# A gather-and-segment-sum layer: VectorE's gate moved by two gathers, K made by pairs ahead of the edge loop and most of Q inside it

## The chip, the cores and the metric

One core of a Trainium2 chip runs the whole program. The metric is the device time of one execution in microseconds. Five engines work at once, each through its own list of instructions: TensorE (PE, its weight loads are PEld), VectorE (DVE), ScalarE (ACT), GpSimd (POOL) and SyncE (SP), which here only issues transfers. They wait for each other by semaphores.

## The reference

A graph layer on 6250 nodes with 256 features and 106250 edges, sorted by their target node:

```python
h = jnp.maximum(_layernorm(x), 0.0)
eq = h @ Wq + bq
ek = h @ Wk + bk
e = edge_attr @ We + be
m = jax.nn.relu(eq[dst] + ek[src] + e)
ft = jax.ops.segment_sum(m, dst, num_segments=6250)
out = x + ft @ Wr + br
```

## The kernel before

Products are made in float32 precision out of three: each operand is split into a rounded high part and the rest, and high x high, high x low and low x high are added (`split_product`).

**The node stage** makes two tables in DRAM, `k_table` (`ek`) and `q_table` (`eq`, as a high and a low part). It goes over 52 blocks of 128 nodes. For a block, ScalarE applies the layernorm and the relu (`make_h`, hn), TensorE turns it (`turn_h`), ScalarE and VectorE split it (`h_hi`, `h_lo`), TensorE multiplies with Wk and Wq side by side, 512 columns (`node_product`), VectorE adds the biases (`add_bias`), ScalarE and GpSimd split the Q half (`round_q`, `make_q_lo`), and SyncE stores both (`store_tables`). The row statistics (VectorE, bn_stats), and the variances, scales and shifts that GpSimd makes from them in three parts of the blocks, run ahead of it. Beside it VectorE works out which 48 nodes each group of edges can touch, its window (`dst_groups`, a table of ranges that goes to DRAM and back, `widest_span`, `window_starts`), and clears ft, which lies where x was.

**The edge loop** takes 208 groups of 512 edges, four to a body, 52 bodies. n is the group, u its place in the body. For a group, GpSimd issues four gathers of 128 rows of `k_table` (`gather`, L511), SyncE loads 512 KB of edge features (`load_edge`), the edges' places in the window (`load_row`) and 48 rows of the two Q parts (`load_window`). ScalarE and VectorE split the edge features (`edge_high`, `edge_low`), ScalarE makes a one-hot matrix (`make_pick`), TensorE multiplies the edges with We and adds the Q row of each edge by the one-hot (`edge_product`, 28 matmuls), VectorE adds the gathered K rows (`add_rows`, L853), ScalarE and VectorE make the high and low part of the relu (`message_high`, `message_low`), VectorE makes the one-hot for the sum (`make_send`), TensorE sums into the window (`window_sum`), ScalarE takes it out (`take_sum`), TensorE turns it, VectorE adds it to ft (`add_sum`). Once a body, a block of 128 nodes that no later edge touches is finished: `ft_high`, `ft_low`, `emit` (the product with Wr), `finish`, and a store. Three blocks are left for the end.

Each engine's order is written out in its `steps`. Edge features, gathered rows and windows have four buffers, messages and products two. A gather of group n + 4 waits for the add of group n. The first lines of `add_rows` are the ones that matter below:

```python
if not (last and u + LEAD >= UNROLL + 1):
    dve.wait_ge(s_wrote, TILES * (n + LEAD))
after(dve, s_prod, n)
dve.wait_ge(s_rows[slot], 16 * TILES * (body + 1))
```

`s_wrote` counts the gathers whose descriptors GpSimd has written; `s_prod` the edge products; `s_rows` the landed gathers. With TILES 4 and LEAD 2 the add for group n waits, beside its operands, until gather 4n + 7 (counted from 0) is written: the whole of the group after it.

## Time and profile before

| | us |
|---|---|
| median of 3 runs | 1207.78 |
| lowest and highest | 1205.33, 1208.57 |
| the profiled execution, its own time | 1209.95 |
| its span (first to last instruction) | 1208.1 |

| engine | busy us | share of the span | instructions |
|---|---|---|---|
| PE | 1124.0 | 93% | 8760 |
| DVE | 948.3 | 78% | 1361 |
| ACT | 858.8 | 71% | 1467 |
| POOL | 865.7 | 72% | 935 |

A busy share is an average over stages and includes the modelled ends of pipelined matmuls, so it doesn't say by itself which engine bounds. What does is the chain of work that ended last, and within a stage the idle time ahead of an engine's instructions and what ended it. Times in the rows below are from the start of the span.

### The profile page before, as it was taken

What the parts mean: (1) busy time and instruction counts of PE and PEld (TensorE: products, weight loads), DVE (VectorE), ACT (ScalarE), POOL (GpSimd) and SP (SyncE); (2) the same over time, 40 slices, a digit from 0 to 9 for tenths busy, and PEclk for the clock granted to TensorE, in tenths of its full rate; (3) what the DMA queues carried; (4) which work ended last, traced back from release to release, by engine and by line L of the source; (5) the groups of instructions that cost most, each with busy time, mean ns of one, the idle gap of its engine ahead of it and who ended that gap; (6) DMA issues with size and microseconds to landing.
All of it is one profiled execution on the core that took longest, in us unless ns stands there. A gap on an engine that the chain in (4) does not pass through costs nothing.

```text
span 1208.1 us, 33452 instructions
## 1 busy us (share of the span) xinstructions
PE 1124.0 (93%) x8760; PEld 1068.4 (88%) x8760; DVE 948.3 (78%) x1361; ACT 858.8 (71%) x1467; POOL 865.7 (72%) x935
## 2 busy tenths in 40 slices
PE   1998799999999999999999999999999999999997
PEld 1776789999999999999999999999999999999996
DVE  6888488787888787878787878888787878787874
ACT  2766577777777777777777777777777777777772
POOL 4544777777777777777777777777777777777771
PEclk9999899999999999999999999999999999999997
DMA  8878877888888888888888888888888888888871
GB/s 269 272 246 294 246 245 248 265 253 263 250 263 254 255 259 261 254 258 254 264 251 261 256 257 262 254 262 251 267 247 271 243 270 249 264 250 263 254 216 48
DMA packets 166437, 304.11 MB, mean 252 GB/s; under 512 B 30533, under 2 KB 112710, under 8 KB 166422
## 3 DMA queue, kind: packets, MB, share of 16 engines
q1 hardware_dynamic: 126486, 194.84, 48.3%
q0 software_dynamic: 39936, 109.11, 32.7%
q8 instruction: 5, 0.08, 0.0%
q14 instruction: 10, 0.08, 0.0%
HBM read 275.96 MB, written 27.87 MB: 251 GB/s over the span
## 4 chain that ended last, share of the span: by engine, by line
POOL 50%; issue 31%; PE 13%; DVE 3%; DMA 1%; ACT 1%; POOLq 1%; DVEq 0%; SPq 0%; ACTq 0%
POOL k_rows L511 49%; PE p_sum L955 5%; PE p_edge L955 4%; PE p_sum L1033 1%; PE p_turn L964 1%; DVE stats L697 1%; PE p_turn L955 1%; PE p_edge L1010 1%; DVE m_lo L860 1%; DMA k_rows<-k_table,idx 0%; DMA pre<-in_dst_groups 0%; POOLq L519 0%; PE p_turn L1041 0%; DVE p_edge L853 0%; PE p_turn L1020 0%
## 5 line engine op out<-in xcount | busy, mean ns | idle before, releaser
L511 POOL DMA_INDIRECT k_rows<-k_table,idx x832 | 808.5, 972 | 256.0 <-issue 244.4
L955 PE MATMUL p_edge<-we_hi,edge_hi 128*128 128x256 f32 x1664 | 482.0, 290 | 48.1 <-DVE m_lo L860 38.5
L955 PE MATMUL p_edge<-we_lo,edge_hi 128*128 128x256 f32 x1664 | 465.7, 280 | 0.0
L955 PE MATMUL p_edge<-we_hi,edge_lo 128*128 128x256 f32 x1664 | 465.3, 280 | 0.0
L853 DVE TENSOR_TENSOR p_edge<-p_edge,k_rows 128x1024 f32<-128x1024 f32 x208 | 256.4, 1233 | 220.7 <-DMA k_rows<-k_table,idx 219.6
L955 PEld LDWEIGHTS p_edge<-we_hi,edge_hi 128*128 128x128 f32 x1664 | 314.7, 189 | 66.1 <-issue 59.4
L623 ACT ACTIVATE m_hi<-p_edge 128x1024 fp32r<-128x1024 f32 x208 | 213.7, 1027 | 196.5 <-DVE p_edge L853 196.5
L955 PEld LDWEIGHTS p_edge<-we_lo,edge_hi 128*128 128x128 f32 x1664 | 315.5, 190 | 0.0
L955 PEld LDWEIGHTS p_edge<-we_hi,edge_lo 128*128 128x128 f32 x1664 | 313.4, 188 | 0.0
L833 DVE TENSOR_TENSOR edge_lo<-edge,edge_hi 128x1024 fp32r<-128x1024 f32 x208 | 253.4, 1219 | 0.9 <-ACT edge_hi L602 0.9
L860 DVE SCALAR_TENSOR_TENSOR m_lo<-p_edge,m_hi 128x1024 fp32r<-128x1024 f32 x208 | 253.3, 1218 | 0.9 <-ACT m_hi L623 0.9
L1010 PE MATMUL p_edge<-q_win,pick 96*128 96x256 f32 x832 | 236.2, 284 | 0.0
L602 ACT ACTIVATE edge_hi<-edge 128x1024 fp32r<-128x1024 f32 x208 | 220.5, 1061 | 5.4 <-PE p_edge L1010 5.4
L1033 PE MATMUL p_sum<-m_hi,send 128*128 128x256 f32 x832 | 208.7, 283 | 0.3 <-ACT sum_rows L630 0.3
L1033 PE MATMUL p_sum<-m_lo,send 128*128 128x256 f32 x832 | 208.7, 283 | 0.0
L1033 PEld LDWEIGHTS p_sum<-m_hi,send 128*128 128x128 f32 x832 | 157.7, 190 | 0.6 <-issue 0.6
L1033 PEld LDWEIGHTS p_sum<-m_lo,send 128*128 128x128 f32 x832 | 157.5, 189 | 0.0
L1010 PEld LDWEIGHTS p_edge<-q_win,pick 96*128 96x128 f32 x832 | 156.3, 188 | 0.0
L612 ACT ACTIVATE rel_g<-rel_row,lane_node 96x512 int16<-96x512 int16 x208 | 147.3, 708 | 3.2 <-DMA rel_row<-rel_table 3.1
L615 ACT ACTIVATE pick<-rel_g 96x512 fp32r<-96x512 int16 x208 | 131.5, 632 | 6.6
L630 ACT ACTIVATE sum_rows<-p_sum 128x256 f32<-128x256 f32 x208 | 79.7, 383 | 67.0 <-PE p_sum L1033 66.6
L1020 PE MATMUL p_turn<-ident,sum_rows 128*128 128x128 f32 x416 | 80.0, 274 | 2.9 <-DVE ft L876 2.5
(103 smaller groups left out, 967.4 us busy)
## 6 DMA issues: line engine op xcount, KB each, us to landing
edge<-in_edges SPq DMA_DIRECT2D x208, 512.0 KB
rel_row<-rel_table SPq DMA_DIRECT2D x208, 96.0 KB
q_win<-q_table SPq DMA_DIRECT2D x416, 48.0 KB
q_table<-m_hi SPq DMA_DIRECT2D x52, 256.0 KB, 2.3
k_rows<-k_table,idx POOLq DMA_INDIRECT x832
pre<-in_x SPq DMA_DIRECT2D x55, 128.0 KB, 2.9
out_rows<-pre SPq DMA_DIRECT2D x55, 128.0 KB, 1.7
ft<-in_x SPq DMA_DIRECT2D x4, 1664.0 KB, 10.7
```

Of the source, the lines that this page charges most:

```text
L511: nc.gpsimd.indirect_dma_start(out=k_rows[:, slot, j, :], out_offset=None, in_=k_table, in_offset=bass.IndirectOffsetOnAxis(ap=idx[:, slot ...
L602: nc.scalar.activation(edge_hi[:, slot % 2], edge[:, slot], ACT.Copy).then_inc(s_ehi, 1)
L612: nc.scalar.activation(gap[:], rel_row[:, slot, :], ACT.Abs, scale=-1.0, bias=lane_node[:, bass.ds(ps, 1)]).then_inc(s_gap, 1)
L615: nc.scalar.activation(pick[:, slot % 2, :], gap[:], ACT.Relu, bias=1.0, scale=-1.0)\
L623: nc.scalar.activation(m_hi[:, slot % 2, :], p_edge[:, slot % 2, :], ACT.Relu).then_inc(s_mhi, 1)
L833: nc.vector.tensor_tensor(edge_lo[:, slot % 2], edge[:, slot], edge_hi[:, slot % 2].bitcast(F32), ALU.subtract).then_inc(s_elo, 1)
L853: nc.vector.tensor_tensor(p_edge[:, slot % 2, :], p_edge[:, slot % 2, :], k_rows[:, slot].rearrange("p t d -> p (t d)"), ALU.add).then_inc ...
L860: nc.vector.scalar_tensor_tensor(m_lo[:, slot % 2, :], p_edge[:, slot % 2, :], 0.0, m_hi[:, slot % 2, :].bitcast(F32), ALU.max, ALU.subtract)\
L955: ins = nc.tensor.matmul(target, a(h), b[:, h, :], start=(start and h == 0 and n == 0), stop=(stop and h == HALVES - 1 and n == 2))
L1010: ins = nc.tensor.matmul(target, pick[:, slot % 2, tile], q_win[:, slot, :], start=False, stop=True)
L1020: ins = nc.tensor.transpose(p_turn[:, 0, h * LANES:(h + 1) * LANES], sum_rows[:, slot % 2, h * LANES:(h + 1) * LANES], ident[:])
L1033: ins = nc.tensor.matmul(p_sum[:, 0, 0:D], send[:, slot % 2, j, :], m[:, slot % 2, j * D:(j + 1) * D], start=(j == 0 and m is m_hi), stop= ...
```

## The change

The description of the change compares it with a version that isn't shown here, in which the gate of `add_rows` stood four gathers later. Against the kernel before, which is the one measured here:

- **The gate.** LEAD now counts gathers, not groups: the add for group n waits until gather 4n + 5 is written, two fewer than before.
- **The node stage makes K alone**, for 50 blocks, two at a time (`turn_h`, `h_hi`, `h_lo`, `k_product`, `copy_k`, `store_k` of a pair i). bk goes to the Q side, where all three biases are added up, and reaches the edge product as two further rows of the one-hot product (98 rows for 96). Q is made there for the first two pairs only (`first_q_product`). x comes in six parts, the first of four blocks. The loops of this stage are written out. The work on the nodes of the groups stands between pairs 9 and 22. GpSimd clears ft.
- **The other 46 blocks of Q are made in the edge loop**, one a body: x is loaded once more (`load_next_x`), and `next_h`, `turn_next_h`, `next_h_high`, `next_h_low`, `next_q_product`, `next_q_high`, `next_q_low`, `store_next_q` stand between the steps of the four groups. SyncE loads a window only once the Q rows for it are stored.
- **Finishing a block** moves: `ft_high` from the third group of a body to the second, `ft_low` from the fourth to the third, behind `message_low` and `finish`. br is one product of 128 rows (two are not zero) in place of two products of one row.
- **The one-hot for the sum** has 48 columns, not 128, and the sum 48 rows. GpSimd starts to gather before it reads the number of passes. TensorE's loop holds two bodies.

```diff
-NORM_STARTS = (0, BLOCKS // 4, BLOCKS // 2, BLOCKS)
...
+NODE_BLOCKS = 50
+NODE_PAIRS = NODE_BLOCKS // 2
+FIRST_PAIRS = 2
+PAIR_ORDER = tuple(range(FIRST_PAIRS, NODE_PAIRS)) + tuple(range(FIRST_PAIRS))
+BLOCK_ORDER = tuple(2 * v + i for v in PAIR_ORDER for i in range(2))
+NORM_PARTS = ((4, 8), (8, 16), (16, 28), (28, 40), (40, NODE_BLOCKS), (0, 4))
+NORM_ENDS = tuple(sum(e - s for s, e in NORM_PARTS[:c + 1]) for c in range(len(NORM_PARTS)))
 NRING = 4
...
+FIRST_Q = NRING
+Q_BODIES = NODE_BLOCKS - FIRST_Q
...
+STATS_AHEAD = 12
+STATS_PER_PAIR = (4, 4, 4) + (3,) * 22
 LEAD = 2
...
+            load_x(0)
+            load_x(1)
             sp.dma_start(dst_g[:], dst_groups.rearrange("(p c) e -> p c e", c=CHUNKS)).then_inc(s_dst, 16)
...
+            for i in range(NODE_PAIRS):
+                store_k(i)
+                if i == 13:
+                    sp.wait_ge(s_prep, 4)
+                    sp.dma_start(range_table[0].rearrange("(p c) -> p c", c=CHUNKS), low_g[:]).then_inc(s_range, 16)
+                    sp.dma_start(range_table[1].rearrange("(p c) -> p c", c=CHUNKS), top_g[:]).then_inc(s_range, 16)
...
+                if i == 15:
+                    sp.wait_ge(s_range, 32)
+                    sp.dma_start(ranges[:], range_table.unsqueeze(0).to_broadcast([LANES, 2, GROUPS]))\
+                        .then_inc(s_ranges, 16)
...
+            sp.wait_ge(s_qfirst, 16 * FIRST_Q)
             for u in range(UNROLL):
                 load_window(0, u)
+            sp.wait_ge(s_hn, NODE_BLOCKS)
+            load_next_x(0)
...
+            def loads(it):
+                if not isinstance(it, int):
+                    sp.wait_ge(s_qnext, (it - 2) * 16)
+                elif it > 2:
+                    sp.wait_ge(s_qnext, (min(it, Q_BODIES + 2) - 2) * 16)
+                for u in range(UNROLL):
+                    if u == 1 and (not isinstance(it, int) or it > 1):
+                        store_next_q(it - 2)
+                    load_edge(it, u)
+                    load_row(it, u)
+                    load_window(it, u)
+                    if u == 2 and (not isinstance(it, int) or it < Q_BODIES):
+                        load_next_x(it)
+                    if u == 3:
+                        if not isinstance(it, int) or it > 1:
+                            store_out(it - 2)
+                        load_out_x(it - 1)
+
...
-            def make_q_lo(b, u):
-
-                after(pool, s_qhi, b)
-                stored(pool, s_qstore, b, u)
-                nc.gpsimd.tensor_tensor(q_parts[:, u, 1], kq[:, u, D:2 * D], q_parts[:, u, 0].bitcast(F32),
-                                        ALU.subtract).then_inc(s_qlo, 1)
...
+            for part in range(len(NORM_PARTS)):
+                variance(part)
+                scale_and_shift(part)
...
+            clear_blocks = [slice(c * BLOCKS // CLEARS, (c + 1) * BLOCKS // CLEARS) for c in range(CLEARS)]
+            ready_at = [max([BLOCK_ORDER.index(b) + 1 for b in range(c.start, min(c.stop, NODE_BLOCKS))], default=0)
+                        for c in clear_blocks]
+            for c in sorted(range(CLEARS), key=lambda c: ready_at[c]):
+
+                pool.wait_ge(s_hn, ready_at[c])
+                nc.gpsimd.memset(x_all[:, clear_blocks[c], :], 0.0).then_inc(s_cleared, 1)
...
             for u in range(UNROLL):
+                if u == 2:
+                    pool.wait_ge(s_blo, 1)
+                if u == 3:
+                    pool.wait_ge(s_esplit, 2)
+                    pool.wait_ge(s_rsplit, 2)
                 gather(0, u)
+            bodies = passes_of(pool)
...
-            def round_q(b, u):
-
-                after(act, s_kq, b)
-                stored(act, s_qstore, b, u)
-                nc.scalar.activation(q_parts[:, u, 0], kq[:, u, D:2 * D], ACT.Copy).then_inc(s_qhi, 1)
...
+            def make_h(i):
+
+                b = 2 * PAIR_ORDER[i]
+                starts = [s for s, _ in NORM_PARTS]
+                if b in starts:
+                    act.wait_ge(s_shift, starts.index(b) + 1)
+                after(act, s_hT, i - 2)
+                for j in range(2):
+                    nc.scalar.activation(hn[:, (2 * i + j) % NRING, :], x_all[:, b + j, :], ACT.Relu,
+                                         bias=shift[:, b + j:b + j + 1], scale=rstd[:, b + j:b + j + 1])\
+                        .then_inc(s_hn, 1)
...
+            def copy_k(i):
+
+                after(act, s_kp, i)
+                k_stored(act, i - NRING)
+                nc.scalar.activation(k_out[:, i % NRING, :], p_sum[:, i % 2, :], ACT.Copy).then_inc(s_kcopy, 1)
...
+            make_h(0)
+            for i in range(NODE_PAIRS):
+                if i + 1 < NODE_PAIRS:
+                    make_h(i + 1)
+                h_hi(i)
+                if i > 0:
+                    copy_k(i - 1)
...
             def ft_high(it):
 
                 block_cols = bass.ds(out_block(it) * LANES, LANES)
-                after(act, s_ft, it * UNROLL - 1)
+                after(act, s_ft, it * UNROLL - 2)
...
+            def next_h(it):
+
+                after(act, s_hqT, it - 1)
+                act.wait_ge(s_xq, (it + 1) * 16)
+                act.sem_inc(s_go_act, 1)
+                nc.scalar.activation(hq, xq, ACT.Relu, bias=shift[:, bass.ds(it + FIRST_Q, 1)],
+                                     scale=rstd[:, bass.ds(it + FIRST_Q, 1)]).then_inc(s_hq, 1)
...
+                    if u == 0 and q:
+                        next_h(it)
+                    if u == 1 and q:
+                        next_h_high(it)
+                    if u == 3 and q:
+                        next_q_high(it)
                     message_high(it, u)
...
-                    if u == 2:
+                    if u == 1:
                         ft_high(it)
...
-            def add_bias(b, u):
-
-                after(dve, s_kqp, b)
-                stored(dve, s_kstore, b, u)
-                after(dve, s_qlo, b - NRING)
-                nc.vector.tensor_tensor(kq[:, u, :], p_sum[:, u % 2, :], bias[:], ALU.add).then_inc(s_kq, 1)
...
+            for i in range(NODE_PAIRS):
+                h_lo(i)
...
+                for k in range(ready, min(ready + STATS_PER_PAIR[i], NODE_BLOCKS)):
+                    row_statistics(k)
+                ready += STATS_PER_PAIR[i]
...
             def add_rows(it, u, last=False):
                 body, slot, n, _, _ = visit(it, u)
 
-                if not (last and u + LEAD >= UNROLL + 1):
-                    dve.wait_ge(s_wrote, TILES * (n + LEAD))
+                if not (last and u + 1 >= UNROLL):
+                    dve.wait_ge(s_wrote, TILES * (n + 1) + LEAD)
...
             def ft_low(it):
 
                 block_cols = bass.ds(out_block(it) * LANES, LANES)
-                after(dve, s_ft, it * UNROLL)
+                after(dve, s_ft, it * UNROLL - 1)
...
+            def next_h_low(it):
+
+                after(dve, s_hqhi, it)
+                after(dve, s_qnp, it - 1)
+                nc.vector.tensor_tensor(hT_lo[:, 1, :], p_next, hT_hi[:, 1, :].bitcast(F32), ALU.subtract)\
+                    .then_inc(s_hqlo, 1)
+
+            def next_q_low(it):
+
+                after(dve, s_qnhi, it)
+                nc.vector.tensor_tensor(q_next[:, 1, :], p_next, q_next[:, 0, :].bitcast(F32), ALU.subtract)\
+                    .then_inc(s_qnlo, 1)
...
+            def steps(it, first=False, last=False, q=False):
                 for u in range(UNROLL):
                     if not (first and u < 3):
                         w0 = window_of(it, u - 3)
+                    if u == 2:
+                        after(dve, s_fhi, it)
                     if u == 3:
-                        after(dve, s_fhi, it)
-                    if u == 0:
-                        after(dve, s_flo, it - 1)
+                        after(dve, s_flo, it)
                     add_rows(it, u, last)
                     make_send(it, u)
                     if not (first and u < 3):
                         add_sum(it, u - 3, w0)
                     if not (last and u + 2 >= UNROLL):
                         edge_low(it, u + 2)
-                    if u == 3:
+                    message_low(it, u)
+                    if u == 1 and q:
+                        next_h_low(it)
+                    if u == 3 and q:
+                        next_q_low(it)
+                    if u == 2:
+                        if not first:
+                            finish(it - 1)
                         ft_low(it)
...
-                        finish(it - 1)
...
+            def k_product(i):
+
+                after(pe, s_hhi, i)
+                after(pe, s_hlo, i)
+                after(pe, s_kcopy, i - 2)
+                for j in range(2):
+                    u = (2 * i + j) % NRING
+                    ins = split_product(p_sum[:, i % 2, j * D:(j + 1) * D], turned(hT_hi, u), turned(hT_lo, u),
+                                        wk_hi, wk_lo)
+                ins.then_inc(s_kp, 1)
...
             def out_product(target, u):
 
-                for n, b in enumerate((br_hi, br_lo)):
-                    nc.tensor.matmul(target, ones[:], b[:], start=(n == 0), stop=False)
-                return split_product(target, lambda h: hT_hi[:, u, h * LANES:(h + 1) * LANES],
-                                     lambda h: hT_lo[:, u, h * LANES:(h + 1) * LANES], wr_hi, wr_lo, start=False)
+                nc.tensor.matmul(target, bias_lanes[:], br_rows[:], start=True, stop=False)
+                return split_product(target, turned(hT_hi, u), turned(hT_lo, u), wr_hi, wr_lo, start=False)
...
+            def next_q_product(it):
+
+                after(pe, s_hqhi, it)
+                after(pe, s_hqlo, it)
+                split_product(p_next, turned(hT_hi, 1), turned(hT_lo, 1), wq_hi, wq_lo).then_inc(s_qnp, 1)
...
+                    if u == 0 and q:
+                        turn_next_h(it)
+                    if u == 2 and q:
+                        next_q_product(it)
                     if u == 0 and not first:
                         emit(it - 1)
 
```

The order of the built program shows three places. First VectorE, from the third to the fourth group of a loop body (u = 2, 3). p_edge is the group's product, ft the node sums, pre the finished block. Before:

```order
L853 TENSOR_TENSOR p_edge<-p_edge,k_rows 128x1024 [waits k_rows_gathered_2,edge_product_done,gather_descriptors_written]
...
L833 TENSOR_TENSOR edge_lo<-edge,edge_hi 128x1024 [waits edge_hi_ready]
L860 SCALAR_TENSOR_TENSOR m_lo<-p_edge,m_hi 128x1024 [waits m_hi_ready]
...
L850 ISA [waits ft_hi_ready]
L853 TENSOR_TENSOR p_edge<-p_edge,k_rows 128x1024 [waits k_rows_gathered_3,edge_product_done,gather_descriptors_written]
...
L833 TENSOR_TENSOR edge_lo<-edge,edge_hi 128x1024 [waits edge_hi_ready]
L883 ISA [waits out_product_done,ft_added]
L883 TENSOR_TENSOR hT_lo<-ft,hT_hi 128x256
L860 SCALAR_TENSOR_TENSOR m_lo<-p_edge,m_hi 128x1024 [waits m_hi_ready]
```

And after, the third group:

```order
L954 ISA [waits ft_hi_ready]
L957 TENSOR_TENSOR p_edge<-p_edge,k_rows 128x1024 [waits k_rows_gathered_2,edge_product_done,gather_descriptors_written]
...
L937 TENSOR_TENSOR edge_lo<-edge,edge_hi 128x1024 [waits edge_hi_ready]
L964 SCALAR_TENSOR_TENSOR m_lo<-p_edge,m_hi 128x1024 [waits m_hi_ready]
...
L998 TENSOR_TENSOR pre<-p_turn,pre 128x256 [waits out_stored]
L987 ISA [waits out_product_done,ft_added]
L987 TENSOR_TENSOR hT_lo<-ft,hT_hi 128x256
```

The finished block's add and ft_low stand behind this group's m_lo now (they were in the second and the fourth group), and this group waits for ft_high. The waits of the add are by the same three semaphores; only the count of the last differs. Second ScalarE in the node stage, before (two blocks; k_rows and m_hi stand for buffers that share their memory):

```order
L541 ACTIVATE hn<-ft,norm 128x256 [waits h_transposed]
L548 ACTIVATE hT_hi<-p_turn 128x256 [waits kq_product_done,h_transposed]
L554 ACTIVATE m_hi<-k_rows 128x256 [waits q_table_stored_0,kq_ready]
L541 ACTIVATE hn<-ft,norm 128x256 [waits h_transposed]
L548 ACTIVATE hT_hi<-p_turn 128x256 [waits kq_product_done,h_transposed]
L554 ACTIVATE m_hi<-k_rows 128x256 [waits q_table_stored_1,kq_ready]
```

And after (two pairs, four blocks):

```order
L637 ACTIVATE hn<-ft,norm 128x256 [waits h_transposed]
L637 ACTIVATE hn<-ft,norm 128x256
L645 ACTIVATE hT_hi<-p_turn 128x512 [waits k_product_done,h_transposed]
L651 ACTIVATE k_rows<-p_sum 128x512 [waits k_table_stored_1,k_product_done]
L637 ACTIVATE hn<-ft,norm 128x256 [waits h_transposed]
L637 ACTIVATE hn<-ft,norm 128x256
L645 ACTIVATE hT_hi<-p_turn 128x512 [waits k_product_done,h_transposed]
L651 ACTIVATE k_rows<-p_sum 128x512 [waits k_table_stored_2,k_product_done]
```

The pass that rounded Q is gone; ScalarE now takes K out of the product, 512 columns at a time. Third GpSimd between the node stage and the first gathers, before (the last of the Q low parts, then the gathers):

```order
L482 TENSOR_TENSOR m_hi<-k_rows,m_hi 128x256 [waits q_table_stored_3,q_hi_ready]
...
L275 TENSOR_LOAD more_passes [waits window_table_ready]
L275 ISA x2
L511 DMA k_rows<-k_table,idx 128x256 [waits k_table_stored_3,k_table_stored_2,idx_ready,k_table_stored_1,q_lo_ready,k_table_stored_0]
L511 DMA k_rows<-k_table,idx 128x256 x3
L511 DMA k_rows<-k_table,idx 128x256 [waits idx_ready]
```

And after:

```order
L557 TENSOR_SCALAR norm<-norm 128x4 [waits layernorm_step]
L583 MEMSET ft 128x1280 [waits hn_ready] x3
...
L583 MEMSET ft 128x1280 [waits hn_ready]
L595 DMA k_rows<-k_table,idx 128x256 [waits k_table_stored_0,idx_ready,k_table_stored_3,k_table_stored_1,k_table_stored_2]
...
L595 DMA k_rows<-k_table,idx 128x256 [waits bias_lo_ready,idx_ready]
...
L595 DMA k_rows<-k_table,idx 128x256 [waits idx_ready,edge_weights_split,output_weights_split]
L595 DMA k_rows<-k_table,idx 128x256 x3
L312 TENSOR_LOAD more_passes [waits window_table_ready]
```

The Q parts no longer stand ahead of the gathers, the clearing of ft does, and the third and fourth group's gathers wait for the weights whose raw copies lie in their buffers.

## Rows read from the trace of the kernel before

**Rows 1.** The page, chain of work that ended last, by engine

```profile
POOL 50%; issue 31%; PE 13%; DVE 3%; DMA 1%; ACT 1%; POOLq 1%; DVEq 0%; SPq 0%; ACTq 0%
```

**Rows 2.** Groups: line engine op, out<-in, count | busy, mean ns | idle before, releaser

```profile
L511 POOL DMA_INDIRECT k_rows<-k_table,idx x832 | 808.5, 972 | 256.0 <-issue 244.4
```

**Rows 3.** Timeline of POOL: start us, us, engine, line, op [idle before <-releaser]

```profile
121.08 1.20 POOL L511 DMA_INDIRECT k_rows<-k_table,idx  x1 [2.83 <-issue]
...
498.12 1.17 POOL L511 DMA_INDIRECT k_rows<-k_table,idx  x1 [0.30 <-issue]
499.60 0.95 POOL L511 DMA_INDIRECT k_rows<-k_table,idx  x1 [0.30 <-issue]
500.85 0.95 POOL L511 DMA_INDIRECT k_rows<-k_table,idx  x1 [0.30 <-issue]
502.10 0.97 POOL L511 DMA_INDIRECT k_rows<-k_table,idx  x1 [0.30 <-issue]
...
1181.84 0.94 POOL L511 DMA_INDIRECT k_rows<-k_table,idx  x1 [0.30 <-issue]
```

**Rows 4.** Timeline of DVE over the same gathers

```profile
496.92 1.22 DVE L833 TENSOR_TENSOR edge_lo<-edge,edge_hi 128x1024 fp32r<-128x1024 f32 x1
498.06 0.42 DVE L883 TENSOR_TENSOR hT_lo<-ft,hT_hi 128x256 fp32r<-128x256 f32 x1
...
500.77 1.23 DVE L853 TENSOR_TENSOR p_edge<-p_edge,k_rows 128x1024 f32<-128x1024 f32 x1 [1.16 <-DMA k_rows<-k_table,idx]
...
502.34 1.22 DVE L833 TENSOR_TENSOR edge_lo<-edge,edge_hi 128x1024 fp32r<-128x1024 f32 x1
```

**Rows 5.** Timelines of DVE and POOL at two long gathers

```profile
132.48 1.22 DVE L833 TENSOR_TENSOR edge_lo<-edge,edge_hi 128x1024 fp32r<-128x1024 f32 x1
...
132.60 1.93 POOL L511 DMA_INDIRECT k_rows<-k_table,idx  x1 [0.30 <-issue]
...
201.78 1.21 DVE L833 TENSOR_TENSOR edge_lo<-edge,edge_hi 128x1024 fp32r<-128x1024 f32 x1
...
202.54 1.26 POOL L511 DMA_INDIRECT k_rows<-k_table,idx  x1 [0.30 <-issue]
```

**Rows 6.** DMA issues: out<-in engine op, count, KB each, median us to landing

```profile
pre<-in_x SPq DMA_DIRECT2D x55, 128.0 KB, 2.9
out_rows<-pre SPq DMA_DIRECT2D x55, 128.0 KB, 1.7
...
k_table<-k_rows SPq DMA_DIRECT2D x52, 128.0 KB, 2.7
...
ranges<-range_table SPq DMA_DIRECT2D x1, 208.0 KB, 7.0
```

**Rows 7.** Node stage: timeline rows, then a group and one line's row

```profile
5.31 1.22 DVE L688 TENSOR_REDUCE top_g<-pre 104x2 f32<-104x1024 int32 x1 [5.19 <-DMA pre<-in_dst_groups]
...
11.59 4.34 DVE L697 BATCH_NORM_STATS2 stats<-ft 128x6 f32<-128x256 f32 x13
...
21.49 1.58 ACT L541 ACTIVATE hn<-ft,norm 128x256 f32<-128x256 f32 x3 [2.09 <-POOL norm L476]
...
117.98 0.33 SPq L322 DMA_DIRECT2D k_table<-k_rows  x1
...
L541 ACT ACTIVATE hn<-ft,norm 128x256 f32<-128x256 f32 (+1 forms) x52 | 30.6, 593 | 3.1 <-POOL norm L476 2.1 <-issue 0.9
...
L580 ACT ACTIVATE we_hi<-k_rows x1: 615/615/615, 49.5 to 49.5; 128x512 fp32r<-128x512 f32 x1
```

**Rows 8.** Busy us of 400:800 (PE, PEld, DVE, ACT, POOL, clock, DMA, GB/s); PE timeline

```profile
400.00:800.00 400.00, 387.38 (x3153) 375.12 (x3152) 322.33 (x434) 299.28 (x492) 304.03 (x316) 1.00 0.84 258
...
520.07 0.35 PE L955 MATMUL p_edge<-we_hi,edge_hi 128*128 128x256 f32 x1 [0.65 <-DVE m_lo L860]
...
520.95 0.28 PE L955 MATMUL p_edge<-we_hi,edge_hi 128*128 128x256 f32 x1
```

**Rows 9.** Timeline of DVE, the add for the last group

```profile
1187.51 1.23 DVE L853 TENSOR_TENSOR p_edge<-p_edge,k_rows 128x1024 f32<-128x1024 f32 x1 [1.15 <-ACT hT_hi L639]
```

More of the change, by code:

```diff
@@ L408, in loads @@
                     if u == 3:
-                        if not first:
-                            store_out(it - 2)
+                        store_out(it - 2)
                         load_out_x(it - 1)
-            loads(1, first=True)
-            with sp.Fori(2, bodies) as it:
+            for it in (1, 2):
                 loads(it)
+            with sp.Fori(3, Q_BODIES) as it:
+                loads(it)
+            for it in (Q_BODIES, Q_BODIES + 1):
+                loads(it)
+            sp.wait_ge(s_qnext, Q_BODIES * 16)
+            with sp.Fori(Q_BODIES + 2, bodies) as it:
+                later_loads(it)
             store_out(bodies - 2)
@@ L504, in gather @@
+            for v in range(NODE_PAIRS - NRING, NODE_PAIRS):
+                k_stored(pool, v)
             def gather(it, u):
@@ L583, in _ @@
[L583 to L588 removed]
+            act.dma_start(w_raw[:, :, 0:D], Wk.rearrange("(h p) n -> p h n", p=LANES)).then_inc(s_wk, 16)
+            act.wait_ge(s_const, 3)
+            nc.scalar.activation(table_of[:], ident[:, 0:1], ACT.Sqrt).then_inc(s_table, 1)
@@ L663, in _ @@
                 make_pick(0, u)
-            steps(0, first=True)
-            with act.Fori(1, bodies - 1) as it:
+            steps(0, first=True, q=True)
+            with act.Fori(1, Q_BODIES) as it:
+                steps(it, q=True)
+            with act.Fori(Q_BODIES, bodies - 1) as it:
                 steps(it)
@@ L929, in _ @@
             for u in range(UNROLL - 3, UNROLL):
[L930 to L933 removed]
+                add_sum(bodies - 1, u, window_of(bodies - 1, u))
             finish(bodies - 1)
@@ L977, in _ @@
-            pe.wait_ge(s_const, 3)
-            def node_step(t, u, last=False):
-                if not (last and u + 2 >= NRING):
-                    turn_h(NRING * t + u + 2, (u + 2) % NRING)
-                node_product(NRING * t + u, u)
-            turn_h(0, 0)
-            turn_h(1, 1)
-            pe.wait_ge(s_wsplit, 3)
-            for u in range(NRING):
-                node_step(0, u)
-            with pe.Fori(1, TURNS - 1) as it:
-                for u in range(NRING):
-                    node_step(it, u)
@@ L996, in edge_product @@
+            pe.wait_ge(s_const, 3)
+            turn_h(0)
+            pe.wait_ge(s_klow, 1)
+            for i in range(NODE_PAIRS):
+                if i + 1 < NODE_PAIRS:
+                    turn_h(i + 1)
+                k_product(i)
+            pe.wait_ge(s_blo, 1)
+            for v in range(FIRST_PAIRS):
+                first_q_product(v)
             def edge_product(it, u):
```

549 lines of the change are left out of this document (294 added, 255 removed).

## The prediction

> **What bounds the kernel now.** I read the chain of work that ended last first: it is GpSimd's gathers and the fixed step between them, 50% and 31% of the span, and PE's whole share is 13% [rows 1]. TensorE's 93% busy is therefore not the bound by itself. The groups of instructions then say how long the gathers are: 832 of them, 972 ns mean, with 256 us of idle ahead of them, of which 244 are "issue", that is, nothing that the profile shows is waited for [rows 2]. So GpSimd never waits for a buffer. The timeline gives the pace: the first gather starts at 121.08, the last ends at 1181.84 + 0.94 = 1182.78 [rows 3]. The span is thus three terms: 121.1 before the first gather, 1061.7 for 832 gathers, 25.3 behind the last.
>
> An undisturbed gather takes 0.95 and the next starts 0.30 later, a pace of 1.25 [rows 3]; 832 of these are 1040. The other 22 us are gathers that took longer, and the timeline of VectorE beside them says which: the gather at 498.12 took 1.17, and VectorE's hT_lo<-ft ran from 498.06 to 498.48 [rows 3, 4]. At 132.60 one took 1.93, while edge_lo ran from 132.48 to 133.70; at 202.54 one took 1.26, while edge_lo ended at 202.99 [rows 5]. In all three the gather ended 0.81 to 0.83 after the VectorE instruction did. Both instructions read two operands from SBUF. The add into p_edge (500.77 to 502.00) reads one from PSUM, and the gather that starts under it, at 500.85, takes its 0.95 [rows 3, 4]. I read this as: a gather that is starting while VectorE holds a two-SBUF-operand instruction waits until that ends.
> The Trainium skill says as much on the page "SBUF — State Buffer", section "SBUF: two separate sides": a shared port pair is locked for the whole instruction, by a VectorE instruction with two SBUF inputs against a GpSimd instruction that reads SBUF, and the other side fully blocks. The trace agrees, with the 1.93. By that rule alone one could not tell how often it happens here; that depends on the phase, which follows.
>
> **What the gate does.** Before its add for group n VectorE waits for gather 4n+7 to be written; so the add starts just behind a gather's end (500.77 after 499.60 + 0.95 = 500.55), edge_lo comes 1.57 later, at 502.34, when the gather of 502.10 has begun, and costs next to nothing: that gather takes 0.97 [rows 3, 4]. The wait is not a lack of data: it sets the phase. At the start of the loop, where the add was not at its usual place, three gathers took 1.9 (one is shown).
>
> **Part 1, the gate two gathers sooner.** The new wait is for gather 4n+5. Two gathers are the same phase, so if this wait still ends last, nothing is lost. But the rows of group n, whose last gather is 4n+3, must by then have landed: only 2 x 1.25 = 2.5 us after the gather ended, against 5.0 before. The trace has no landing time for a gather. The nearest rows are transfers of the same size, 128 KB: 1.7 us from issue to landing for the output, 2.7 for the K table, 2.9 for x [rows 6]. These medians lie on both sides of 2.5, and the queues are not idle (DMA share 0.84 in the loop [rows 8]). So in part of the groups landing will end last, the add comes x late, and edge_lo ends x late into the next gather, which loses about x (rule above, up to 1 us). A gather that loses x also delays the gate of the next group by x, so a steady lateness x costs about x/2 per group. Lower end: 0, landing always within 2.5. Upper end: landing at 2.9 plus half a microsecond of queueing, x = 0.9, 0.45 per group, 208 x 0.45 = 94 us. I take 0.11 per group, 23 us, near the 2.7 row (x = 0.2, half of it 0.1).
>
> **Part 2, less work before the first gather.** Before, 52 node blocks make K and Q one block at a time between the first hn at 21.49 and the last K store at 117.98; the first gather follows 3.1 later [rows 7, 3]. After, the first x to arrive is 4 blocks ahead of the node lists instead of 13 behind them. The lists' 416 KB were there at 5.31; I take that for the 512 KB of x. Four statistics take 4/13 of 4.34 = 1.3 [rows 7]; from the last of 13 statistics, 11.59 + 4.34 = 15.93, to the first hn were 5.6. First hn at 5.3 + 1.3 + 5.6 = 12.2.
> Then 25 pairs, of K alone. ScalarE has two hn (593 ns each, some 0.5 from start to start) and two 128x512 passes (615 ns for we_hi, some 0.52 from start to start) [rows 7]: 2.05 per pair. TensorE has 12 matmuls at 0.12 (six matmuls and the pick product from 520.07 to 520.95 [rows 8]) and four turns, 1.7. But K's copy waits for the chain high part, low part (0.6 each), product 1.5 and three handovers, 2.6 after the high part, with two pairs in flight; I take 2.3 per pair, 57.5. On top: the early pairs wait for layernorm parts that GpSimd makes one after the other (5.6 each, as above; about 5 in sum); VectorE's four passes over the node lists, now inside the loop (1.22 [rows 7], one of them 2.5; 4 of some 6 not hidden); and the ranges, which go to DRAM and back between pairs 13 and 16: the load alone took 7.0 [rows 6], of which one pair hides under 2. I take 6. Sum 12.2 + 57.5 + 5 + 4 + 6 = 84.7, store 0.4 and landing 2.7 [rows 6], and 3 for what the unrolled stage waits at its start and seams: first gather at about 91, range 84 to 102. Gain 30 (19 to 37). Clearing ft moves to GpSimd and is hidden there; the last of it waits for the last hn, some 5 us ahead of the last store.
>
> **Part 3, Q moves into the loop.** In 46 of 52 bodies ScalarE gets three passes (0.59, 0.36 and 0.42 by the passes of the same shapes in the node stage), VectorE two of 0.42, TensorE 6 matmuls and 2 turns, 0.85, less one bias product, 0.12. Nothing of this has two SBUF operands. The gate leaves VectorE 1.1 to 1.2 idle per group (1.16 at 500.77 [rows 4]), which takes 0.42; ScalarE waits as long for the add. TensorE is the tight one: 12.6 us idle in 400 [rows 8], 0.64 of a body of 20.3, and its 0.65 waits for m_lo [rows 8] show that it follows VectorE. If all idle is really free the body just fits; if not, TensorE's body is 20.4 against GpSimd's 20.0 and the loop keeps its old pace. The extra 384 KB per body (q_table out, x in) raise the loop's traffic of 258 GB/s [rows 8] by 19, 7%, which only feeds part 1's lateness.
> ft_low moves from the fourth group to behind the third group's m_lo. It will start some 4.2 behind the add's start (edge_lo ends 2.8 behind it [rows 4], then m_lo and the finished block's add), three gathers and 0.4 on, where a gather has already begun; the 0.22 per body that it costs now (1.17 for 0.95) goes: 52 x 0.22 = 11 gained, inside the 22 above.
>
> **Part 4, the start and the end.** The first add needs q windows that are stored only after K is done; I put it some 4 us behind its gate, so for ten groups or more the phase is not set: 5 to 8 us, against about 3 now; I take 7. Behind the last gather: the add for the group before last no longer waits for it (2 gathers, 2.5 us), and the last add waited 1.15 for ft_hi [rows 9], made a group sooner now. I take 3 gained of 25.3.
>
> **Sum.** Loop 832 x 1.25 = 1040, plus 23, plus 7 = 1070, against 1061.7: +8. Before it -30, behind it -3. Together -25 on the profiled 1209.95 (span 1208.1): 1185. That execution lies 2.2 above the median 1207.78, so **1183 us** by the median.
>
> **Rivals.** (a) The phase holds: landing is always within 2.5 us. For it: the 1.7 row, and a new issue order may put the 512 KB edge loads away from the gathers that matter. Loop 1040 + 7, so -15 -30 -3 = -48: 1160. (b) Slower: landing ends last nearly everywhere. For it: the 2.9 row, share 0.84 before the extra 7%. It decides from the point where the loss per group passes 0.25 us: 1047 + 52 = 1099, +37 -30 -3 = +4, the bound of what a measurement here tells from no change (0.3%, 3.6 us). At 0.35 per group, 73 us, the time is 1233. Against it: the half that the gate gives back. (c) TensorE becomes the bound: a body of 20.4, 52 of them 1061, no change in the loop: -33, 1175; it lies inside the forecast's band. (d) The sooner gate does nothing because another wait takes its place, ft_hi at the third group, which now comes from the second; it would lose phase once a body, up to 0.9 x 52 / 2 = 23 us, which is the forecast over again.
>
> **Chances.** Forecast (1170 to 1204, with c and d) 0.50; (a), below 1170, 0.22; (b), above 1211, 0.19; between, within 0.3%, 0.09. Faster 0.72, same 0.09, slower 0.19. The range goes from 1157 (a with the best start) to 1220 (b at 0.29 per group).
>
> **What would show it.** First gather near 91 (over 102 breaks part 2). Gathers' mean: 0.95 is (a), 0.98 the forecast, over 1.03 is (b). VectorE's add must start in some groups 0.1 to 1 us off a gather's end, with a gather of 1.1 to 1.9 behind it; if all adds sit on a gather's end and no gather is long, part 1 is wrong. If GpSimd waits for p_edge or idx, TensorE is the bound, and c holds.

## The result and the profile after

The changed kernel takes 1241.87 us (median of 10 runs, 1238.14 to 1252.68), the kernel before 1208.17 beside it: a ratio of 1.0298, 95% interval 1.0265 to 1.033. It is slower by 3%, where faster was forecast. The profiled execution took 1242.94, its span 1240.8.

The chain of work that ended last has less of GpSimd and its issue step than before [rows 1], more of TensorE (23%, 13% before), and 12% of DMA, nearly all of it the transfers of gathered rows. The groups of instructions say where the time is: a gather takes 1055 ns in the mean, 972 before [rows 2]. First the chain by engine, then two groups (count | busy, mean ns | idle before, and what ended it):

```profile
POOL 32%; PE 23%; issue 23%; DMA 12%; DVE 5%; ACT 1%; DVEq 1%; POOLq 1%; SPq 1%; ACTq 0%
```

```profile
L595 POOL DMA_INDIRECT k_rows<-k_table,idx x832 | 878.1, 1055 | 260.5 <-issue 248.0 <-ACT idx L678 10.7 <-DVE p_edge L957 1.8
...
L957 DVE TENSOR_TENSOR p_edge<-p_edge,k_rows 128x1024 f32<-128x1024 f32 x208 | 256.3, 1232 | 247.9 <-DMA k_rows<-k_table,idx 217.0 <-PE p_edge L1149 13.2 <-ACT hT_hi L723 12.9
```

GpSimd still waits for little but its own issue step (248.0 of 260.5), so the span is again three terms. The timeline of GpSimd gives them, and shows two long gathers:

```profile
89.75 1.22 POOL L595 DMA_INDIRECT k_rows<-k_table,idx  x1 [6.94 <-issue]
...
499.59 1.48 POOL L595 DMA_INDIRECT k_rows<-k_table,idx  x1 [0.30 <-issue]
501.38 0.95 POOL L595 DMA_INDIRECT k_rows<-k_table,idx  x1 [0.30 <-issue]
...
512.84 0.94 POOL L595 DMA_INDIRECT k_rows<-k_table,idx  x1 [0.30 <-issue]
514.09 0.95 POOL L595 DMA_INDIRECT k_rows<-k_table,idx  x1 [0.30 <-issue]
515.34 0.95 POOL L595 DMA_INDIRECT k_rows<-k_table,idx  x1 [0.30 <-issue]
516.60 1.36 POOL L595 DMA_INDIRECT k_rows<-k_table,idx  x1 [0.30 <-issue]
...
1220.43 0.95 POOL L595 DMA_INDIRECT k_rows<-k_table,idx  x1 [0.31 <-issue]
```

| us of the profiled execution | before | after |
|---|---|---|
| before the first gather | 121.1 | 89.75 |
| first gather to the end of the last | 1061.7 | 1131.6 |
| behind it | 25.3 | 19.4 |

The loop is 70 us longer, more than the 37 gained on its two sides. VectorE beside those gathers:

```profile
499.03 1.22 DVE L937 TENSOR_TENSOR edge_lo<-edge,edge_hi 128x1024 fp32r<-128x1024 f32 x1
...
514.35 1.23 DVE L957 TENSOR_TENSOR p_edge<-p_edge,k_rows 128x1024 f32<-128x1024 f32 x1 [2.53 <-DMA k_rows<-k_table,idx]
...
515.92 1.22 DVE L937 TENSOR_TENSOR edge_lo<-edge,edge_hi 128x1024 fp32r<-128x1024 f32 x1
```

The add at 514.35 starts 0.57 after the end of a gather (512.84 + 0.94 = 513.78), not 0.22 as in [rows 3, 4]; before, 190 of 200 adds start within 0.25 of the end of their gate's gather. So edge_lo, 1.57 behind it, covers the start of the gather at 516.60, which takes 1.36 and ends 0.82 after edge_lo (517.96 against 517.14). The gather at 499.59 ended 0.82 after its edge_lo too (501.07 against 500.25). I went through both timelines for all gathers from the second body on: 159 that began under an edge_lo lost 85.4 us together, 21 that began under a send lost 2.4. That is all but 1 us of what gathers lose there; in the kernel before they lose 20. Of 200 adds only 37 start within 0.25 us of the end of gather 4n + 5, on which the gate waits; the mean distance is 1.21.

### The profile page after: what moved, and what is told of

It reads as the page before. It is cut to its first block, busy times and chain, and to the rows that moved or that the text cites. A ratio compares the mean times of both kernels' runs of the same rounds, so it can differ in the third digit from the quotient of the medians.

```text
span 1240.8 us, 33568 instructions
## 1 busy us (share of the span) xinstructions
PE 1115.8 (90%) x9081; PEld 1081.4 (87%) x9081; DVE 936.2 (75%) x1359; ACT 886.4 (71%) x1558; POOL 915.1 (74%) x934
## 4 chain that ended last, share of the span: by engine, by line
POOL 32%; PE 23%; issue 23%; DMA 12%; DVE 5%; ACT 1%; DVEq 1%; POOLq 1%; SPq 1%; ACTq 0%
POOL k_rows L595 32%; PE p_edge L1084 12%; DMA k_rows<-k_table,idx 11%; PE p_sum L1172 4%; PE p_sum L1084 3%; PE p_edge L1149 2%; DVE m_lo L964 2%; DVE edge_lo L937 1%; DVE p_edge L957 1%; PE p_turn L1100 1%; DMA ft<-in_x 1%; DVEq L970 1%; DVE send L945 1%; PE p_turn L1159 1%; ACT hn L637 0%
## 5 line engine op out<-in xcount | busy, mean ns | idle before, releaser
L595 POOL DMA_INDIRECT k_rows<-k_table,idx x832 | 878.1, 1055 | 260.5 <-issue 248.0
L957 DVE TENSOR_TENSOR p_edge<-p_edge,k_rows 128x1024 f32<-128x1024 f32 x208 | 256.3, 1232 | 247.9 <-DMA k_rows<-k_table,idx 217.0
L1149 PE MATMUL p_edge<-q_win,pick 98*128 98x256 f32 x832 | 236.8, 285 | 0.0
L1172 PE MATMUL p_sum<-m_hi,send 128*48 128x256 f32 x832 | 205.0, 280 | 0.3 <-ACT sum_rows L714 0.3
L1172 PE MATMUL p_sum<-m_lo,send 128*48 128x256 f32 x832 | 204.5, 280 | 0.0
L1149 PEld LDWEIGHTS p_edge<-q_win,pick 98*128 98x128 f32 x832 | 157.4, 189 | 0.0
L714 ACT ACTIVATE sum_rows<-p_sum 48x256 f32<-48x256 f32 x208 | 77.4, 372 | 75.9 <-PE p_sum L1172 75.2
L1172 PEld LDWEIGHTS p_sum<-m_hi,send 128*48 128x48 f32 x832 | 101.7, 122 | 0.6 <-issue 0.5
L1172 PEld LDWEIGHTS p_sum<-m_lo,send 128*48 128x48 f32 x832 | 101.2, 122 | 0.1
```

The lines of the kernel that those rows point to most:

```text
L595: nc.gpsimd.indirect_dma_start(out=k_rows[:, slot, j, :], out_offset=None, in_=k_table, in_offset=bass.IndirectOffsetOnAxis(ap=idx[:, slot ...
L957: nc.vector.tensor_tensor(p_edge[:, slot % 2, :], p_edge[:, slot % 2, :], k_rows[:, slot].rearrange("p t d -> p (t d)"), ALU.add).then_inc ...
L1149: ins = nc.tensor.matmul(target, pick[:, slot % 2, tile], q_win[:, slot, :], start=False, stop=True)
L1172: ins = nc.tensor.matmul(p_sum[0:WIN, 0, 0:D], send[:, slot % 2, j, :], m[:, slot % 2, j * D:(j + 1) * D], start=(j == 0 and m is m_hi), s ...
```

## The experiments

The theory: the rows of a group have not landed when the sooner gate opens, so landing sets the start of the adds, the adds lose their place between the gathers, and edge_lo then holds gathers back. The main rival: the Q work in the loop (instructions and transfers) costs the time, whatever the gate. The distances of adds below are all worked out as above, from the starts of adds and the ends of gathers in the two timelines, groups 4 to 203.

**The gate put back, all else as changed** (`after_gate7`):

```diff
-                    dve.wait_ge(s_wrote, TILES * (n + 1) + LEAD)
+                    dve.wait_ge(s_wrote, TILES * (n + 1) + 4)
```

> The changed kernel with the add's gate back at gather 4n+7, as in the kernel before; all else changed stays. Theory (the sooner gate lets the landing of the rows end last, the adds lose their phase, and edge_lo then holds back gathers): gathers' mean back at 0.95 to 0.98 us, loop 1045 to 1062 us against 1131.6, first gather still near 90, time 1155 to 1175 us. Rival (the Q work and its traffic in the loop cost the time, whatever the gate): the loop stays above 1110, time above 1220 us.

Measured 1159.74 us, ratio to the kernel before 0.9634 (0.9614 to 0.9654); loop 1048.2, first gather 90.43, behind the last 19.2. A row of the groups, then GpSimd and VectorE beside each other, then the busy time of the engines between 400 and 800 us (PE, PEld, DVE, ACT, POOL, clock, DMA share, GB/s):

```profile
L595 POOL DMA_INDIRECT k_rows<-k_table,idx x832 | 794.9, 955 | 260.4 <-issue 257.9
```

```profile
501.01 0.94 POOL L595 DMA_INDIRECT k_rows<-k_table,idx  x1 [0.30 <-issue]
...
503.52 0.95 POOL L595 DMA_INDIRECT k_rows<-k_table,idx  x1 [0.30 <-issue]
504.77 0.95 POOL L595 DMA_INDIRECT k_rows<-k_table,idx  x1 [0.30 <-issue]
```

```profile
501.99 1.23 DVE L957 TENSOR_TENSOR p_edge<-p_edge,k_rows 128x1024 f32<-128x1024 f32 x1 [0.30 <-DMA k_rows<-k_table,idx]
...
503.56 1.22 DVE L937 TENSOR_TENSOR edge_lo<-edge,edge_hi 128x1024 fp32r<-128x1024 f32 x1
```

```profile
400.00:800.00 400.00, 397.26 (x3332) 392.73 (x3332) 339.46 (x480) 322.26 (x559) 302.71 (x320) 1.00 0.90 281
```

The add starts 0.04 behind a gather's end (501.95), edge_lo 0.04 behind a gather's start, and ends at 504.78, as the next gather begins: none of these gathers loses anything. Nor does edge_lo, which takes its 1.22 although the gather of 503.52 runs: the hold is one-sided here. The gate alone is 83 us of the changed kernel's loop, and the Q work costs the loop next to nothing once the gate is right (all gathers together lose 8 us, 22 before): it runs more instructions of every engine per microsecond than before [rows 8] at a shorter pace. The rival falls. TensorE has 2.7 us idle in 400, so it only just fits.

**The same gate in the kernel before** (`before_gate5`), nothing else changed:

```diff
-                    dve.wait_ge(s_wrote, TILES * (n + LEAD))
+                    dve.wait_ge(s_wrote, TILES * (n + 1) + 2)
```

> The kernel before with only its gate moved to gather 4n+5. Theory (the gate alone loses the phase): gathers' mean 1.03 to 1.07 us, loop 1110 to 1140 against 1061.7, time 1255 to 1290 us. Rival (the Q work in the loop is the cause): time 1200 to 1215 us, gathers' mean 0.97.

```profile
L511 POOL DMA_INDIRECT k_rows<-k_table,idx x832 | 848.1, 1019 | 256.1 <-issue 228.0
```

Measured 1246.46, ratio 1.0343 (1.0324 to 1.0362), loop 1101.3. The gate alone makes the kernel before slower, by the mechanism of the theory, but by less than I expected, in the gathers' mean too: 40 us in the loop, not the changed kernel's 83. The mean distance of an add from gather 4n + 5 is 0.69 here and 1.21 there; why, the next-but-one experiment asks.

**The lock taken away** (`before_gate5_psum`): the same, with edge_lo's second operand read from a PSUM bank that the loop doesn't use. It needs a free bank, which the changed kernel doesn't have, so it was not tried there.

```diff
-                nc.vector.tensor_tensor(edge_lo[:, slot % 2], edge[:, slot], edge_hi[:, slot % 2].bitcast(F32),
-                                        ALU.subtract).then_inc(s_elo, 1)
+                nc.vector.tensor_tensor(edge_lo[:, slot % 2], edge[:, slot],
+                                        p_sum[:, 1, :].unsqueeze(1).to_broadcast([LANES, HALVES, GROUP]), ALU.is_gt).then_inc(s_elo, 1)
```

> As the kernel before with the gate at 4n+5, but edge_lo reads its second operand from a PSUM bank that nothing else uses in the loop (a comparison with what lies there, in place of the low part, so the sums are others). Theory (gathers are held back by instructions with two SBUF operands): the adds stay off the gathers' ends, yet nearly all gathers take 0.95 us, mean 0.95 to 0.98, loop 1042 to 1062, time 1185 to 1210 us. Rival (late adds cost the time by themselves, through buffers or the engines behind them): time as with the gate alone, above 1250 us.

```profile
L511 POOL DMA_INDIRECT k_rows<-k_table,idx x832 | 794.7, 955 | 256.3 <-issue 232.5
```

```profile
504.99 0.94 POOL L511 DMA_INDIRECT k_rows<-k_table,idx  x1 [0.30 <-issue]
506.23 0.95 POOL L511 DMA_INDIRECT k_rows<-k_table,idx  x1 [0.30 <-issue]
```

```profile
505.54 1.22 DVE L833 TENSOR_TENSOR edge_lo<-edge,p_sum 128x1024 fp32r<-128x1024 f32 x1 [0.70 <-issue]
```

Measured 1196.45, ratio 0.9933 (0.991 to 0.9956), loop 1048.0, 53 us less than with the same gate and two SBUF operands. edge_lo takes the same 1.22 and covers the start of the gather at 506.23, which takes its 0.95. None of the 202 gathers that began under an edge_lo (from the second body on) took over 0.98. The operation differs as well, a comparison for a subtraction, but that isn't it: send is a comparison too, with two SBUF operands, and gathers that begin under it are still held in this run. The adds are further off than ever (mean 2.51; more of the idle time ahead of them ends with ft_high, 72.8 us, than with landing, 41.5), so late adds cost nothing by themselves. The hold itself is what the prediction took from the Trainium skill, "SBUF — State Buffer", section "SBUF: two separate sides", on VectorE instructions with two SBUF inputs; the run shows it for these gathers: with one operand in PSUM only 6 us of loss were left, all of it under send and ft_low's hT_lo, which still read two from SBUF.

**Only edge_lo's place changed** (`after_gate7_swap`): the gate at 4n + 7, where nearly all rows have landed, and edge_lo behind m_lo.

```diff
+                    message_low(it, u)
                     if not (last and u + 2 >= UNROLL):
                         edge_low(it, u + 2)
-                    message_low(it, u)
```

> The changed kernel with its gate back at 4n+7 and edge_lo moved behind m_lo of the same group: nothing more to do, the rows land in time, only edge_lo's place among the gathers is another. It should start some 3.5 us behind the add and end at 4.7, across the start of the gather at 4.05. Theory (phase): that gather loses 0.5 to 0.6 us in every group, mean 1.06 to 1.10, loop 1140 to 1170, time 1250 to 1285 us, with adds still on a gather's end. Rival (it is the late adds that cost, not where edge_lo lies): 1155 to 1180 us.

```profile
L595 POOL DMA_INDIRECT k_rows<-k_table,idx x832 | 909.6, 1093 | 261.3 <-issue 260.2
```

```profile
503.33 1.52 POOL L595 DMA_INDIRECT k_rows<-k_table,idx  x1 [0.30 <-issue]
...
508.92 1.66 POOL L595 DMA_INDIRECT k_rows<-k_table,idx  x1 [0.30 <-issue]
```

```profile
502.82 1.21 DVE L937 TENSOR_TENSOR edge_lo<-edge,edge_hi 128x1024 fp32r<-128x1024 f32 x1
...
508.53 1.22 DVE L937 TENSOR_TENSOR edge_lo<-edge,edge_hi 128x1024 fp32r<-128x1024 f32 x1
```

Measured 1273.99, ratio 1.056 (1.0524 to 1.0597), loop 1163.9. The adds stay at the gate (188 of 200 within 0.25), and yet one gather in nearly each group is long, ending 0.82 after edge_lo (504.85 against 504.03; 510.58 against 509.75): 115.6 us over the same kernel without the swap, 0.56 a group. An order of two instructions on an engine with time to spare costs 10%, with hardly any data late.

**The gate's distance** (`after_gate6`, `after_gate9`, `after_nogate`): the changed kernel with 3, 6 and 0 in place of LEAD's 2 in the line above (for 6 the last group but one of the last body is left out of the wait as well).

> The changed kernel with the gate at gather 4n+6, one later: 3.75 us of undisturbed gathers for the rows to land in place of 2.5. Theory: about half the adds find their rows landed and keep the phase; loss per group 0.1 to 0.25 us against 0.42, loop 1065 to 1100, time 1180 to 1210 us. If any gate but the old one's distance loses the phase: time as now, 1240 us. Rival (Q work in the loop): 1235 to 1245 us.

> The changed kernel with the gate at gather 4n+9, four later than in it. Theory: the same phase as at 4n+7, with the rows landed in all groups; loop 1040 to 1055, some 2.5 us more behind the last gather, time 1155 to 1167 us. Rival (a gate so late holds back buffers, so that GpSimd waits for p_edge or TensorE for its products): loop above 1070, time above 1180 us.

> The changed kernel with a gate that never ends last (gather 4n+3, whose landing is waited for anyway). Theory: at 4n+5 the gate still held about 58 of 208 adds on a gather's end; without it these go too, so the time is as at 4n+5 or somewhat worse, 1238 to 1265 us. Rival (waiting at all is what costs): below 1220 us.

| gate at gather | undisturbed us for the landing | time | ratio to before (95%) | loop | mean gather | adds of 200 within 0.25 us of that gather's end |
|---|---|---|---|---|---|---|
| none that counts (4n+3) | 0 | 1257.11 | 1.042 (1.0383 to 1.0457) | 1144.8 | 1.071 | - |
| 4n+5 (the change) | 2.5 | 1241.87 | 1.0298 (1.0265 to 1.033) | 1131.6 | 1.055 | 37 |
| 4n+6 | 3.75 | 1203.05 | 0.9999 (0.9981 to 1.0017) | 1092.9 | 1.009 | 103 |
| 4n+7 | 5.0 | 1159.74 | 0.9634 (0.9614 to 0.9654) | 1048.2 | 0.955 | 183 |
| 4n+9 | 7.5 | 1157.33 | 0.9591 (0.9566 to 0.9616) | 1043.2 | 0.949 | 199 |

```profile
L595 POOL DMA_INDIRECT k_rows<-k_table,idx x832 | 839.4, 1009 | 260.4 <-issue 254.0
```

```profile
L595 POOL DMA_INDIRECT k_rows<-k_table,idx x832 | 891.2, 1071 | 260.8 <-issue 252.0
```

```profile
L595 POOL DMA_INDIRECT k_rows<-k_table,idx x832 | 789.9, 949 | 260.3 <-issue 258.8
```

(4n + 6, none, 4n + 9.) The loss follows the number of adds that the gate places. The description's version has its gate at 4n + 9; against the changed kernel with only that gate, the change costs some 85 us (1241.87 against 1157.33). Without a gate, add and fourth gather's end lie 3.83 us apart in the mean, 2.2 to 5.2 from the 5th to the 95th percentile.

That isn't the landing alone. No view prints when gathered rows land, but each trace keeps the updates of `s_rows` (a few per cent of them are missing), and the last one of a group is its landing. In the changed kernel it lies 3.90 us behind the end of the fourth gather (median), in 141 of 200 groups after the gate has opened. Landing ended last ahead of 112 adds, the gate ahead of 32, VectorE's instruction before the add ahead of 47 (it runs late from the groups before), and something else ahead of 9. Without a gate the median is 3.45.

4n + 9 has 5 us less in the loop than 4n + 7 and 3.6 more behind the last gather; the two times are not told apart. Both beat the kernel before and the changed one, 4n + 9 by 4.1% against the former.

**What makes the rows late** (`before_gate5_more`, `after_half_edges`). First the kernel before with gate 4n + 5 and 384 KB more of unused transfers a body:

```diff
+                    if u == 1:
+                        sp.dma_start(one_of(more, out_block(it)), hn[:, 2:4, :].rearrange("p a d -> p (a d)"))\
+                            .then_inc(s_more_out, 16)
...
+                    if u == 2:
+                        source = one_block(x_blocks, out_block(it))
+                        sp.wait_ge(s_more_in, it * 16)
+                        sp.dma_start(hn[:, 0, :], source).then_inc(s_more_in, 16)
```

> The kernel before with its gate at gather 4n+5 and, in each body, two more transfers that nothing uses: 256 KB stored and 128 KB loaded, as many bytes and at the same places among the loads as the Q work of the changed kernel has. The gate alone cost 40 us in the loop of the kernel before (1101.3 against 1061.7), while the changed kernel has 83 more than with its gate put back (1131.6 against 1048.2). Theory (the further bytes make the rows land later, so more adds come off the gathers' ends): loop 1115 to 1140, time 1258 to 1285 us, the median from the end of a group's fourth gather to its add up from 3.27 towards 4.18. Rival (the new order of VectorE's and TensorE's work makes up the rest): time 1240 to 1252 us.

```profile
L531 POOL DMA_INDIRECT k_rows<-k_table,idx x832 | 873.3, 1050 | 256.5 <-issue 251.0
```

Measured 1269.48, ratio 1.0517 (1.0487 to 1.0547), loop 1126.6, mean distance 1.04 in place of 0.69, median from fourth gather to add 3.91 in place of 3.27, the landing's own 3.72 in place of 3.00. 25 of the 30 us between the two loops with gate 4n + 5 come from these transfers alone. The last 5 are not settled.

Then the changed kernel with fewer bytes:

```diff
-                sp.dma_start(edge[:, slot], src).then_inc(s_edge[slot], 16)
+                if isinstance(it, int) and it == 0:
+                    sp.dma_start(edge[:, slot], src).then_inc(s_edge[slot], 16)
+                else:
+                    sp.dma_start(edge[:, slot, 0:1], src[:, 0:1]).then_inc(s_edge[slot], 16)
```

> The changed kernel as it is, gate at gather 4n+5, with half of each edge-feature load left out from the second body on (256 KB a group in place of 512; the other half keeps what the first body loaded, so the sums are others). The order of all engines' work is that of the changed kernel. Theory (the rows land too late for this gate because of the other transfers): with some 1 MB less a body the rows land sooner, the adds' mean distance from the end of gather 4n+5 falls from 1.21 to below 0.5, the gathers' mean from 1.055 to 0.95 to 0.99, loop 1045 to 1080, time 1155 to 1190 us. Rival (the landing takes this long by itself, or the adds are late for another reason, such as the products): mean distance above 1, time above 1225 us.

```profile
L598 POOL DMA_INDIRECT k_rows<-k_table,idx x832 | 827.9, 995 | 260.7 <-issue 257.1
```

```profile
400.00:800.00 400.00, 389.65 (x3217) 379.23 (x3216) 328.20 (x463) 310.83 (x541) 305.92 (x309) 1.00 0.74 221
```

Measured 1193.5, ratio 0.9896 (0.9866 to 0.9926), loop 1081.6, mean distance 0.41; a little slower than I expected. With the order and the gate of the changed kernel, 50 us of its loss go when the edge loads are halved, and the median landing falls from 3.90 to 2.65. So the other transfers make the rows late. But at a DMA share of 0.74 (0.83 in the changed kernel) the rows still miss the gate in a third of the groups: this gate is too soon even then.

## Why the prediction was wrong

**What bounds the kernel** was right. GpSimd's gathers, their pace of 1.25, the hold by instructions with two SBUF operands and the 0.81 to 0.83 from that instruction's end to the gather's end stand in every run; taking the second operand out of SBUF showed the cause.

**Part 1, the gate, failed, in one term**: the landing. The prediction named the mechanism and bounded it, lower end 0, upper end x = 0.9 and 94 us, and then took x = 0.2 and 0.11 a group, because one row of a transfer of the same size, the K store's 2.7, lay near. Measured: x = 1.21 in the mean, 87.8 us under edge_lo and send over 204 groups, 0.43 a group, close to the upper end. The rows chosen [rows 6] are single transfers in SyncE's queue, from issue to landing. What decides is another interval, from the end of the fourth of four gathers to the start of the add. It includes those gathers' wait among 512 KB edge loads, and its median is 3.3 us in `before_gate5`, 3.9 in `before_gate5_more` and 4.2 in the changed kernel, not 2.7. The prediction says that the trace has no landing time for a gather. Its views have none, but the updates of `s_rows` kept with the trace of before do: there the rows land 3.31 us behind the fourth gather (median; 2.4 to 5.2 from the 5th to the 95th percentile), later than 2.5 in 177 of 200 groups, with a mean lateness over 2.5 of 1.05. So x near 1, not 0.2, could have been read ahead of the change. Without that reading, with two ends as far apart as 0 and 94 us and no row of the thing itself, the middle would have been no better founded; but the range had to reach the upper end. It stopped at 0.29 a group, and so cut off its own bound.

That a steady lateness costs half of itself is borne out where it is small: 0.25 us a group for a mean of 0.51 with gate 4n + 6, 0.19 for 0.41 with half the edge loads. For 1.21 it is 0.43, about a third. I put that down to adds over 1.2 late, whose edge_lo passes the gather's start and stops costing more; this is argued, not shown by itself. With the adds at the gate and edge_lo at a wrong place, as in the swap, the whole offset is lost in every group (0.56).

**Part 2, the node stage**, was right. First hn forecast 12.2, last K store 84.7 to 85, first gather 91 [rows 7, 3 for before]. ScalarE's first hn, the last K store issues and the first gather (above, 89.75) after:

```profile
12.73 2.08 ACT L637 ACTIVATE hn<-ft,norm 128x256 f32<-128x256 f32 x4 [2.98 <-POOL norm L557]
```

```profile
82.58 4.30 SPq L358 DMA_DIRECT2D k_table<-k_rows  x3
```

The last of these stores is issued by 86.88. The gain is 31.3 for 30 forecast.

**Part 3, Q in the loop**: on the engines it costs nothing, as forecast; with the gate at 4n + 7 TensorE is 397.26 of 400 busy and the body is 20.2. ft_low's loss is gone: 49 gathers began under it before and lost 11.1 us, one with the changed order. But "7%" of traffic, "which only feeds part 1's lateness", was passed over as small: as many unused bytes in the kernel before add 25 us to what the gate costs.

**Part 4**: at the start, the gathers of the first ten groups lost 5.0 us (3.3 before) for 7 forecast; behind the last gather 5.9 were gained for 3 forecast.

**The sum**: forecast -30, +8, -3; measured -31.3, +69.9, -5.9, together +32.7 on the span. The term before the loop was right, the one behind it right in direction and half of what was measured; the loop's was wrong, and it decides the sign. **The rivals**: (b), landing last nearly everywhere, came closest: the rows landed behind the gate in 141 of 200 groups. It was priced rightly (1233 at 0.35 a group) and held too unlikely, at 0.19; "the half that the gate gives back" was set against it, but it was already inside its price. (a), the phase that holds, would have given 1160; with the gate two gathers later the changed kernel takes 1159.74, so its sum was right and its condition not met. (c) did not come up: of GpSimd's idle time only 1.8 us end with p_edge. (d) is there, but small: 12.9 of the 247.9 us of idle time ahead of the adds end with ft_hi. The sign that the prediction named for (b), a gathers' mean over 1.03, is there with 1.055.

## What to carry to other kernels

A wait that looks idle can be what keeps two engines out of each other's way: before it is shortened, ask which instruction it places, against what, and which wait ends last when it opens sooner. Set such a gate where the instructions that it places miss the starts of the other engine's (one swap behind the right gate cost 116 us), and far enough behind the transfer that landing never ends last: from 4n + 7, two gathers later cost nothing here, two sooner cost 83 us. A latency that the old gate hides shows in no wait of the old profile; here the semaphore updates kept with its trace had it. Until it is read there, or in a short run with the gate taken out, the range has to hold both ends.

## What the runs showed that I had not expected

384 KB more in a body, on a loop that already moved 258 GB/s [rows 8], with the sooner gate made the adds later by 0.35 us in the mean and the loop longer by 25 us, although no computing engine waits for those bytes; the cost went through the phase.

The wait that a row names doesn't tell the two cases apart. With the gate at 4n + 7, where the gate places the adds, and at 4n + 5, where landing does, most of the add's idle time reads `<-DMA k_rows<-k_table,idx`: 153.0 of 171.9 in the row below, 217.0 of 247.9 above. Of the views, only the distance of the add's start from a gather's end does.

```profile
L957 DVE TENSOR_TENSOR p_edge<-p_edge,k_rows 128x1024 f32<-128x1024 f32 x208 | 256.4, 1232 | 171.9 <-DMA k_rows<-k_table,idx 153.0
```
